# A decoder layer on one core: rows of the product stacks interleaved, and other filler matmuls around the turned maximum

## The chip, the cores and the metric

The kernel runs on one core of a Trainium2 chip. The metric is the time of one execution on the device in microseconds (us). The core has TensorE (PE, with its weight loads as PEld), VectorE (DVE), ScalarE (ACT), GpSimd (POOL) and SyncE (SP), each with its own queue of instructions, and 16 DMA engines that all queues share. They order themselves by semaphores alone.

## What is computed

A post-norm decoder layer on x of 4 x 256 x 256 (elements b, tokens, features), in float32:

```python
qkv = x @ Wqkv.T + b_qkv                       # 16 heads of 16
scores = q @ k.T / sqrt(16) + alibi, causal
x = layernorm(x + (softmax(scores) @ v) @ Wout.T + b_out)
x_dq, w_dq = fp8_quant_dequant(x), fp8_quant_dequant(ctx)   # one amax over the whole tensor each
x = layernorm(x + x_dq @ w_dq + mask)
h = square(relu(x @ ternarize(w_fc)))
x = layernorm(x + h @ ternarize(w_proj))
```

## The kernel before

**Exact scores from bfloat16.** The projection of queries and keys (`project_qk`, L932, eight units of 512 tokens by 128 columns: four of the first two elements, four of the last two) is in float32. ScalarE, VectorE and GpSimd split each value into three bfloat16 parts (L430, L602, L436, L308) in the tile `parts`. Six products of parts (`PRODUCTS`) give a score that is good enough, and a head has only 16 dimensions. So for each of queries and keys the kernel builds a stack: 6 x 16 = 96 rows of products, and above them rows 96 to 101 with the position bias in three parts, ones, and the negated row maximum in three parts. One matmul then contracts the whole stack (99 rows for the maxima, 102 for the scores).

**How the stacks are filled.** SP issues it all (L246): for each element b, for queries and then for keys, one DMA for each product g, which moves one part of 128 partitions x 512 bfloat16 values (1 KB a partition, 128 KB in all) into 16 partitions x 4096 values of the stack. `parts` has the partition 8d + h for dimension d and the head's number h in its half, so that row d of the product takes 8 partitions of the source. These are 48 transfers. Behind those of element 0 the queue holds loads of the natural x, of a bias and of the later weights (L249 to L253). The context (1 MB) and v's weights are loaded from ScalarE's queue, the constant rows of the stacks (three partitions a transfer, 96 KB each) from GpSimd's. TensorE waits for element 0's stacks before the first maxima (`score_max`, L960 to L963), and at the same place for the context's maximum (`ctx_all`), which VectorE takes over the partitions in two steps (L630, a transpose, L635).

**The maxima.** For softmax, scores are first computed with queries on partitions (`score_max`), VectorE reduces them (L648), splits the negated maxima into three parts (L663 to L674, small steps that wait for each other), TensorE transposes them (L985), VectorE copies them to `negm_T`, and ScalarE's queue sends them by a DMA of 12 KB into rows 99 to 101 of the query stack (`send_max`, L442). It goes in halves of 8 heads. `scores` waits for it at pairs 0 and 4 (L974 is the first matmul behind the wait), then ScalarE takes the exponentials (L475), and TensorE multiplies by the values (L1001: float32, four strips of 32 columns of the array side by side). The loop `body` runs the scores of element b beside the maxima of element b + 1, pair by pair. ScalarE sums the absolute weights (L447) before its first exponential. GpSimd adds a bias to the whole residual (L350) at about that time.

**The turned maximum.** After the attention of the last element, a layer norm gives x1 (L728, L731). For the quantisation scale, its largest absolute value is needed over all partitions: VectorE reduces to one column (L807), TensorE transposes that column (L1165), VectorE reduces the row (L809) and works out the scale (L616 to L619), then quantises element by element (L828 to L838). TensorE has nothing to do meanwhile and runs fillers, matmuls whose results nobody reads (`keep_warm`, L922, 128 rows x 256 columns in bfloat16): `WARM_SCALE` = 28 of them ahead of the wait for the maximum, `WARM_QUANT` = 24 between the transpose and the first transpose of quantised values (L1113). Its queue is in program order, so whatever stands behind fillers waits for them.

Of the kernel before, what the change touches and what calls it, by code (L numbers as in the profile page):

```python
# [15 lines left out]
P = 128  # L16
B, S, D, H = 4, 256, 256, 16
HD = D // H
# [12 lines left out]
PRODUCTS = [(0, 0), (0, 1), (1, 0), (1, 1), (0, 2), (2, 0)]  # L31
ROW_BIAS = HD * len(PRODUCTS)
# [16 lines left out]
F1_BANKS = (6, 7, 0, 1)  # L49
# [1 line left out]

WARM_START = 20
WARM_MAXIMA = 4
WARM_SCALE = 28
WARM_QUANT = 24
WARM_TURNED = 4
WARM_UNIT = 10
MAGIC_PAIRS = (2, 3)
# [5 lines left out]
def decoder_kernel(nc, x_nat, x_tr, ctx_in, mask_in, w_qk, b_qk, w_v, b_v, w_out, b_out, w_fc, w_proj,  # L64
                   alibi, out):
    es = ExitStack()
    with es:
        def sb(name, shape, dt=F32):
            return es.enter_context(nc.sbuf_tensor(name, shape, dt))
# [12 lines left out]
        wo = sb("wo", [P, DC, D])  # L82
# [9 lines left out]
        ident = sb("ident", [P, P], BF16)  # L92
        ident_f = sb("ident_f", [P, P])
        ones_f = sb("ones_f", [P, P])
        mask_qk = sb("mask_qk", [P, 2, P], BF16)
# [52 lines left out]
        ps = es.enter_context(nc.psum_tensor("ps", [P, 8, 512], F32))  # L148
# [53 lines left out]
        def cols(b, i, first, count):  # L202

            at = (b * H + i) * S + first
            return slice(at, at + count) if isinstance(b, int) else bass.ds(at, count)
# [26 lines left out]
        @blk_ctx.sync  # L232
        def _(sp):
            xt_v = x_tr.rearrange("(c p) t -> p c t", p=P)
            wqk_v = w_qk.rearrange("(c p) (j n) -> p c j n", p=P, j=4)
            sp.dma_start(wqk[:, :, 0, :], wqk_v[:, :, 0, :]).then_inc(ld["wq0"], 16)
            sp.dma_start(xT[:, :, 0:HALF], xt_v[:, :, 0:HALF]).then_inc(ld["xT0"], 16)
            sp.dma_start(wqk[:, :, 1:4, :], wqk_v[:, :, 1:4, :]).then_inc(ld["wqk"], 16)
            sp.dma_start(xT[:, :, HALF:T], xt_v[:, :, HALF:T]).then_inc(ld["xT1"], 16)


            for b in range(B):
                for qk, stack in ((0, stack_q), (1, stack_k)):
                    for g, pair in sorted(enumerate(PRODUCTS), key=lambda product: product[1][qk]):
                        sp.wait_ge((qk_p0, qk_p1, qk_p2)[pair[qk]], 4 * (b // 2) + 2 * qk + 2)
                        sp.dma_start(stack[HD * g:HD * (g + 1), cols(b, 0, 0, H * S)],  # L246
                                     parts[:, pair[qk], qk, b, :]).then_inc(stacked[b], 16)
                if b == 0:
                    sp.dma_start(x_res[:], x_nat.rearrange("b (c p) n -> p (b c) n", p=P)).then_inc(ld["x"], 16)  # L249
                    sp.dma_start(bo[:], b_out.partition_broadcast(P)).then_inc(ld["bo"], 16)  # L250
                    sp.dma_start(wfc[:], w_fc.rearrange("(c p) n -> p c n", p=P)).then_inc(ld["wfc"], 16)
                    sp.dma_start(wpj[:], w_proj.rearrange("(c p) n -> p c n", p=P)).then_inc(ld["wpj"], 16)
                    sp.dma_start(wo[:], w_out.rearrange("(c p) n -> p c n", p=P)).then_inc(ld["wo"], 16)  # L253
            sp.dma_start(maskb[:], mask_in.rearrange("b a n -> (a b) n").partition_broadcast(P))\
                .then_inc(ld["mask"], 16)


            for b in range(2, B):
                sp.wait_ge(stacked[b], 12 * 16)
                sp.nop().then_inc(stack_ready, 1)  # L260

            out_v = out.rearrange("b (c p) n -> p (b c) n", p=P)
            for n in range(B - 1):
                sp.wait_ge(y_done, 2 * n + 2)
                sp.dma_start(out_v[:, 2 * n:2 * n + 2, :], y_out[:, 2 * n:2 * n + 2, :]).then_inc(stored, 16)
            for k in range(TB - 2, TB):
                sp.wait_ge(y_done, k + 1)
                sp.dma_start(out_v[:, k:k + 1, :], y_out[:, k:k + 1, :]).then_inc(stored, 16)
            sp.wait_ge(stored, 16 * (B + 1))
# [641 lines left out]
        def _(pe):  # L911
            mm = nc.tensor.matmul
# [6 lines left out]
            def keep_warm(count, bank):  # L919

                for n in range(count):
                    mm(ps[:, bank, 0:2 * P], ident[:], mask_qk[:], start=True, stop=True)  # L922
# [20 lines left out]
            for n in range(TB // 2):  # L943
                for i in range(2):
                    k = 2 * n + i
                    for c in range(DC):
                        last = mm(ps[:, n, i * D:(i + 1) * D], xT[:, c, k * P:(k + 1) * P], wv[:, c, :],
                                  start=(c == 0), stop=(c == DC - 1))
# [147 lines left out]
            for i in range(2):  # L1096
                pe.wait_ge(oT_done, B + i)
                for c in range(DC):
                    last = mm(ps[:, BANK_ST + i, 0:D], oT[:, c, i * P:(i + 1) * P], wo[:, c, :],
                              start=(c == 0), stop=(c == DC - 1))  # L1100
# [47 lines left out]
            def back(n):  # L1148
# [11 lines left out]
                        last.then_inc(f2_mm, 1)  # L1160


            keep_warm(WARM_SCALE, F1_BANKS[0])
            pe.wait_ge(x_max, 1)
            nc.tensor.transpose(ps[:, BANK_Y, 0:P], sc[:, 10:11].to_broadcast([P, P]), ident_f[:])\  # L1165
                .then_inc(x_turned, 1)
            keep_warm(WARM_QUANT, F1_BANKS[0])
            for n in range(B + 2):
                if n >= 2:
                    turn_x2(n - 2)  # L1170
# [51 lines left out]
```

## Time and profile before

| | us |
|---|---|
| median of 3 runs | 191.06 (190.32 to 194.9) |
| the profiled execution, its time | 189.84 |
| its span | 187.7 |
| TensorE busy | 144.3 (77%) |
| VectorE busy | 117.6 (63%) |
| ScalarE busy | 84.4 (45%) |
| GpSimd busy | 64.7 (34%) |

How to read it: the span runs from the first to the last event of the profiled execution, and its time is 2.1 us longer. Busy times are sums over the whole span, and stages with different limits are mixed in them. Matmuls overlap each other, and a float32 matmul of the program is two instructions in the trace. Slices of the page are 1/40 of the span, 4.7 us. The granted clock is the share of TensorE's full 2.4 GHz.

### The profile page before, as it was taken

Reading aid. Unit: us, or ns where it says so; the run is one execution under the profiler, and the core shown is the slowest. Engines: PE = TensorE matmul, PEld = TensorE weight load, DVE = VectorE, ACT = ScalarE, POOL = GpSimd, SP = SyncE. Lnnn points to the kernel's source line nnn. Section 1 sums busy time; section 2 is a strip of 40 time slices with the busy share of each in tenths; the row PEclk is TensorE's granted clock in tenths of the full one; section 3 lists DMA queues with packets and bytes.
Section 4 is the critical chain, followed back from the end, with each engine's and each line's share of the span. In section 5 each row is a group of like instructions: output and inputs, shape, how many; then the busy total and the mean of one; then the engine's idle time right before and its main releaser. Section 6 shows DMA issues by size and latency. Waiting matters only on the chain.

```text
span 187.7 us, 3307 instructions
## 1 busy us (share of the span) xinstructions
PE 144.3 (77%) x1116; PEld 98.6 (53%) x1116; DVE 117.6 (63%) x260; ACT 84.4 (45%) x162; POOL 64.7 (34%) x100
## 2 busy tenths in 40 slices
PE   7899920996449299999899988974896597989550
PEld 5347700554238175777687756642684375537440
DVE  0023082538956446995898689696479958666970
ACT  3068020079724244444456357460022344899343
POOL 8507200025830205500200011895030523666663
PEclk9999995599957958999999999998799969999996
DMA  5999999999999700000000000000000000000033
GB/s 136 281 187 75 171 164 220 365 198 178 222 191 212 160 3 3 0 6 3 3 0 3 0 3 3 3 3 0 0 3 0 0 0 0 3 2 0 0 112 112
DMA packets 13828, 14.19 MB, mean 76 GB/s; under 512 B 1532, under 2 KB 12860, under 8 KB 13804
## 3 DMA queue, kind: packets, MB, share of 16 engines
q1 hardware_dynamic: 11632, 12.19, 31.3%
q10 hardware_dynamic: 1816, 1.54, 5.6%
q0 software_dynamic: 368, 0.30, 2.0%
q8 instruction: 7, 0.11, 0.3%
q14 instruction: 5, 0.04, 0.1%
HBM read 6.39 MB, written 1.05 MB: 40 GB/s over the span
## 4 chain that ended last, share of the span: by engine, by line
PE 32%; DVE 18%; DMA 15%; ACT 13%; POOL 10%; issue 7%; SPq 2%; ACTq 1%; DVEq 0%; POOLq 0%
DMA stack_q<-negm_T 7%; PE ps L932 7%; DMA stack_k<-parts 5%; PE ps L960 3%; DVE negm L648 3%; PE ps L1001 3%; PE ps L963 3%; PE ps L974 3%; POOL rstd L330 3%; ACT qk_r L557 3%; DMA xT<-x_tr 3%; ACT qk_t L553 2%; PE ps L975 2%; SPq L246 2%; ACT parts L540 2%
## 5 line engine op out<-in xcount | busy, mean ns | idle before, releaser
L648 DVE TENSOR_REDUCE negm<-ps 128x6 f32<-128x768 f32 x32 | 30.0, 953 | 20.7 <-PE ps L963 12.9
L475 ACT ACTIVATE pT<-ps 128x384 f32<-128x384 f32 x64 | 28.2, 488 | 24.4 <-PE ps L977 24.2
L974 PE MATMUL ps<-mask_kq,ident 128*128 128x256 bf16 x64 | 18.9, 295 | 10.7 <-DMA stack_q<-negm_T 8.4
L960 PE MATMUL ps<-mask_qk,ident 128*128 128x256 bf16 x64 | 19.2, 300 | 6.5 <-DMA stack_k<-parts 6.3
L323 POOL TENSOR_SCALAR ve<-mv 128x2 f32<-128x2 f32 (+1 forms) x13 | 4.6, 351 | 52.7 <-DVE mv L715 52.6
L308 POOL TENSOR_TENSOR parts<-qk_r,parts 128x512 bf16<-128x512 f32 x8 | 9.4, 1186 | 32.1 <-ACT parts L436 32.1
L963 PE MATMUL ps<-stack_k,stack_q 99*128 99x256 bf16 (+1 forms) x64 | 19.0, 297 | 0.0
L975 PE MATMUL ps<-stack_q,stack_k 102*128 102x256 bf16 (+1 forms) x64 | 18.7, 292 | 0.0
L932 PE MATMUL ps<-xT,wqk 128*128 128x512 f32 x32 | 18.0, 711 | 0.6 <-DMA xT<-x_tr 0.6
L427 ACT ACTIVATE qk_t<-ps,bqk 128x512 f32<-128x512 f32 x8 | 5.5, 682 | 25.8 <-PE ps L932 25.8
L922 PE MATMUL ps<-mask_qk,ident 128*128 128x256 bf16 x124 | 16.4, 279 | 0.6 <-DVE x_res L798 0.6
L602 DVE TENSOR_TENSOR qk_r<-qk_t,parts 128x512 f32<-128x512 f32 x8 | 5.5, 688 | 15.7 <-ACT parts L430 13.5
L961 PE MATMUL ps<-stack_k,stack_q 99*128 99x128 bf16 (+1 forms) x64 | 15.1, 237 | 0.0
L974 PEld LDWEIGHTS ps<-mask_kq,ident 128*128 128x128 bf16 x64 | 6.6, 102 | 16.1 <-issue 7.4
L1001 PE MATMUL ps<-pT,v_ones 128*32 128x256 f32 (+1 forms) x256 | 14.2, 343 | 1.0 <-ACT v_ones L493 0.6
L977 PE MATMUL ps<-stack_q,stack_k 102*128 102x128 bf16 (+1 forms) x64 | 14.7, 230 | 0.0
L540 ACT ACTIVATE parts<-x_res,nbias,rstd 128x256 f32<-128x256 f32 x16 | 8.8, 594 | 11.0 <-POOL nbias L335 11.0
L922 PEld LDWEIGHTS ps<-mask_qk,ident 128*128 128x128 bf16 x124 | 12.3, 101 | 2.5 <-issue 1.0
L960 PEld LDWEIGHTS ps<-mask_qk,ident 128*128 128x128 bf16 x64 | 6.8, 106 | 8.9 <-issue 7.6
L932 PEld LDWEIGHTS ps<-xT,wqk 128*128 128x128 f32 x32 | 7.0, 233 | 8.3 <-issue 7.5
L367 POOL TENSOR_TENSOR kv_ctx<-kv_ctx,xT 128x512 f32<-128x512 f32 x4 | 5.2, 1295 | 17.4 <-DVE xT L625 17.4
L1001 PEld LDWEIGHTS ps<-pT,v_ones 128*32 128x32 f32 x256 | 7.1, 112 | 6.6 <-issue 3.5
(130 smaller groups left out, 303.5 us busy)
## 6 DMA issues: line engine op xcount, KB each, us to landing
stack_q<-parts SPq DMA_DIRECT2D x24, 128.0 KB, 6.8
stack_k<-parts SPq DMA_DIRECT2D x24, 128.0 KB, 7.1
xT<-x_tr SPq DMA_DIRECT2D x2, 512.0 KB, 7.9
kv_ctx<-ctx_in ACTq DMA_DIRECT2D x1, 1024.0 KB, 21.7
x_res<-x_nat SPq DMA_DIRECT2D x1, 1024.0 KB, 11.9
y<-parts SPq DMA_DIRECT2D x3, 256.0 KB, 2.1
wfc<-w_fc SPq DMA_DIRECT2D x1, 640.0 KB, 9.8
wpj<-w_proj SPq DMA_DIRECT2D x1, 640.0 KB, 12.3
```

Of the source, the lines that this page charges most:

```text
L475: nc.scalar.activation(pT[:, i % P_SLOTS, :], ps[:, BANK_ST + i % 2, 0:TRI], ACT.Exp)\
L540: nc.scalar.activation(dst[:, k, :], r1[:, k, :], ACT.Identity, bias=nbias[:, u % 2, i:i + 1], scale=rstd[:, u % 2, i:i + 1]).then_inc(sig ...
L648: v.tensor_reduce(negm3[:, 2 * p:2 * p + 2, :], ps[:, bank:bank + 2, 0:TRI].rearrange("p e (a k) -> p e a k", k=P), AX.X, ALU.max, negate= ...
L922: mm(ps[:, bank, 0:2 * P], ident[:], mask_qk[:], start=True, stop=True)
L932: last = mm(ps[:, 4 + n % 4, :], wqk[:, c, j, :], xT[:, c, half * HALF:(half + 1) * HALF], start=(c == 0), stop=(c == DC - 1))
L960: mm(diag(bank), ident[:], mask_qk[:], start=True, stop=False, skip_group_check=True)
L961: mm(ps[:, bank, 0:P], stack_q[0:ROW_MAX, cols(b, i, 0, P)], stack_k[0:ROW_MAX, cols(b, i, 0, P)], start=False, stop=False, skip_group_che ...
L963: last = mm(ps[:, bank, P:TRI], stack_q[0:ROW_MAX, cols(b, i, P, P)], stack_k[0:ROW_MAX, cols(b, i, 0, S)], start=False, stop=True, skip_g ...
L974: mm(diag(bank), ident[:], mask_kq[:], start=True, stop=False, skip_group_check=True)
L975: mm(ps[:, bank, 0:S], stack_k[0:ROWS, cols(b, i, 0, P)], stack_q[0:ROWS, cols(b, i, 0, S)], start=False, stop=False, skip_group_check=True)
L977: mm(ps[:, bank, S:TRI], stack_k[0:ROWS, cols(b, i, P, P)], stack_q[0:ROWS, cols(b, i, P, P)], start=False, stop=True, skip_group_check=Tr ...
L1001: last = mm(ps[32 * j:32 * j + 32, BANK_O, o + k * P:o + S], v_ones[:, k, head(4 * g + j), :], prob[:, 0:S] if k == 0 else prob[:, S:TRI], ...
```

## The change

Two edits. The first gives each product the rows g, g + 6, g + 12, ..., g + 90 of the stack in place of 16g to 16g + 15; number, size, order and queue of the transfers stay. The second replaces the two groups of fillers around the turned maximum. The new ones take 32 or 64 rows (partitions) of the operands each, at the strips 0, 32, 64, 96 or 0, 64, and each strip writes another bank of PSUM. Ahead of the wait for the maximum there are 5 x 4 = 20 in float32, behind the transpose 8 x 2 = 16 of 64 rows and 8 x 4 = 32 of 32 rows in bfloat16.

```diff
-WARM_SCALE = 28
-WARM_QUANT = 24
+WARM_SCALE = 5
+WARM_QUANT = 8
...
-                        sp.dma_start(stack[HD * g:HD * (g + 1), cols(b, 0, 0, H * S)],
+                        sp.dma_start(stack[g:ROW_BIAS:len(PRODUCTS), cols(b, 0, 0, H * S)],
                                      parts[:, pair[qk], qk, b, :]).then_inc(stacked[b], 16)
...
-            keep_warm(WARM_SCALE, F1_BANKS[0])
+            def keep_warm_rows(count, rows, stationary, moving, banks):
+
+                for n in range(count):
+                    for j in range(P // rows):
+                        at = slice(rows * j, rows * (j + 1))
+                        mm(ps[:, banks[j], 0:2 * P], stationary[at], moving[at], start=True, stop=True)
+
+            keep_warm_rows(WARM_SCALE, 32, ident_f, wo[:, 0, :], (0, 1, 2, 3))
             pe.wait_ge(x_max, 1)
...
-            keep_warm(WARM_QUANT, F1_BANKS[0])
+            keep_warm_rows(WARM_QUANT, 64, ident, mask_qk, (0, 1))
+            keep_warm_rows(WARM_QUANT, 32, ident, mask_qk, (0, 1, 2, 3))
```

On TensorE, between the last projection of the attention (L1099) and the first transpose of quantised values (L1113), the order of the program was and is (`ident_f` and `ident` are identity matrices, `wo` the output weights, `mask_qk` the causal mask, `sc` the tile of scalars):

```order
 L1099 MATMUL ps<-wo,oT 128x256 x4
-L922 MATMUL ps<-mask_qk,ident 128x256 x28
-L1165 MATMUL ps<-ident_f,sc 128x128
-L922 MATMUL ps<-mask_qk,ident 128x256 x24
+L1168 MATMUL ps<-wo,ident_f 128x256 x20
+L1172 MATMUL ps<-ident_f,sc 128x128
+L1168 MATMUL ps<-mask_qk,ident 128x256 x48
 L1113 MATMUL ps<-ident,stack_q 128x128 x4
```

The transpose of the maximum stays where it is, with other groups before and behind it. The order on the other engines and on SP's queue is the same as before.

## Rows read from the trace of the kernel before

**Rows 1.** The page's slices: the clock granted to TensorE, the DMA engines' busy share

```profile
PEclk9999995599957958999999999998799969999996
DMA  5999999999999700000000000000000000000033
```

**Rows 2.** The chain that ended last: start us, us, what

```profile
23.07 9.78 DMA stack_k<-parts
47.08 7.14 DMA stack_q<-negm_T
60.00 5.61 DMA stack_q<-negm_T
```

**Rows 3.** Timeline of SP's queue: start us, us, engine line operation

```profile
32.82 3.95 SPq L246 DMA_DIRECT2D stack_q<-parts  x6
53.52 3.87 SPq L246 DMA_DIRECT2D stack_k<-parts  x6
```

**Rows 4.** DMA issues: KB each, median us from issue to landing

```profile
stack_k<-parts SPq DMA_DIRECT2D x24, 128.0 KB, 7.1
stack_k<-alibi POOLq DMA_DIRECT2D x1, 96.0 KB, 14.9
y<-parts SPq DMA_DIRECT2D x2, 128.0 KB, 1.7
```

**Rows 5.** Windows of 2 us: us, PE, PEld, DVE, ACT, POOL, PEclk, DMA, GB/s

```profile
14.00:16.00 2.00, 2.00 (x7) 1.14 (x6) 0.86 (x2) 1.97 (x5) 1.32 (x2) 1.00 1.13 64
34.00:36.00 2.00, 2.00 (x9) 1.30 (x8) 1.80 (x3) 0.00 (x0) 0.00 (x0) 0.50 1.04 370
52.00:54.00 2.00, 0.00 (x0) 0.00 (x0) 1.90 (x4) 0.00 (x0) 1.41 (x1) 0.50 1.16 183
```

**Rows 6.** Timelines of VectorE, ScalarE and GpSimd, 24 to 52 us

```profile
24.00 2.29 DVE L630 TENSOR_REDUCE sc<-kv_ctx 128x1 f32<-128x2048 f32 x1 [6.21 <-DMA kv_ctx<-ctx_in]
28.60 0.28 DVE L635 TENSOR_REDUCE sc<-ps 128x1 f32<-128x128 f32 x1
43.65 0.17 DVE L663 TENSOR_TENSOR negm<-negm 128x8 f32<-128x8 f32 x1
46.97 2.72 DVE L648 TENSOR_REDUCE negm<-ps 128x6 f32<-128x768 f32 x3
48.91 4.50 POOL L350 TENSOR_TENSOR x_res<-x_res,bo 128x2048 f32<-128x2048 f32 x1
49.72 3.72 DVE L663 TENSOR_TENSOR negm<-negm 128x8 f32<-128x8 f32 x1
51.16 0.18 ACT L447 ACTIVATION_READ_ACCUMULATOR pT<-wpj 128x1 f32 x1
```

**Rows 7.** Sends of the maxima at L442, two stretches: duration, first and last start

```profile
L442 ACTq DMA_DIRECT2D stack_q<-negm_T x2: 786/786/787, 71.8 to 81.0; - x2
L442 ACTq DMA_DIRECT2D stack_q<-negm_T x2: 757/764/772, 89.6 to 98.5; - x2
```

**Rows 8.** TensorE's timeline around the turned maximum

```profile
134.91 3.22 PE L922 MATMUL ps<-mask_qk,ident 128*128 128x256 bf16 x28 [0.61 <-DVE x_res L798]
138.28 0.32 PE L1165 MATMUL ps<-ident_f,sc 128*128 128x128 f32 x1 [0.15 <-DVE sc L807]
138.44 2.78 PE L922 MATMUL ps<-mask_qk,ident 128*128 128x256 bf16 x24
142.46 0.40 PE L1113 MATMUL ps<-ident,stack_q 128*128 128x128 bf16 x4 [1.23 <-DVE stack_q L838]
```

**Rows 9.** TensorE's timeline: a packed group, a float32 projection

```profile
61.58 0.86 PE L1001 MATMUL ps<-pT,v_ones 128*32 128x256 f32 x16 [0.43 <-ACT v_ones L493]
103.47 1.99 PE L1031 MATMUL ps<-wo,oT 128*128 128x256 f32 x8
```

**Rows 10.** Windows of 1 us, columns as in rows 5

```profile
149.00:150.00 1.00, 0.00 (x0) 0.00 (x0) 1.00 (x5) 0.72 (x2) 0.24 (x1) 1.00 0.00 0
150.00:151.00 1.00, 0.58 (x3) 0.58 (x4) 0.07 (x1) 0.37 (x1) 0.76 (x3) 0.72 0.00 0
```

## The prediction

> **What bounds the kernel now.** I read the page's slices first. The DMA line stands at 9 from the second slice to the 14th, that is to about 65 us, and at 0 from there to the last two slices [rows 1]. So there are two stretches: 65 us in which transfers may be the limit, and 120 us of computation in which they can't be. The chain of waits agrees: the DMA pieces above 5 us in it, other than the first load, are three, and all are writes into the stacks, 9.78, 7.14 and 5.61 us [rows 2]. Whatever comes off them comes off the end, since from 65 us on nothing but engines is left, and their work is a fixed list.
>
> Why are they slow? SP's timeline shows the stack transfers of elements 1 to 3 issued back to back from 32.82 to 57.39 us, 36 of them, four rows such as the two that I show [rows 3]: 24.57 / 36 = 0.68 us each for 128 KB, 190 GB/s. Each lands about 7 us after its issue, where an output transfer of the same size on an empty queue lands in 1.7 us [rows 4]. So some 5 us of the 7 are a queue. The windows say what the engines can do [rows 5]: 370 GB/s at 34 to 36 us, where the natural x and the weights come in, each over 128 partitions; 183 GB/s at 52 to 54 us, where each transfer goes to 16 neighbouring partitions; and 64 GB/s at 14 to 16 us, while the constant rows go to three partitions each (96 KB in up to 14.9 us [rows 4]). The fewer partitions a transfer writes, the lower the rate. Pieces are 1 KB in the x load and in the stack transfers alike, so the size isn't it. That the source is SBUF in the one and DRAM in the other is not excluded; it is the first rival.
>
> **The change at SP's L246.** Nothing is added or removed: 48 transfers, the same source, bytes and pieces. Product g goes to partitions g, g+6, ... g+90 in place of 16g to 16g+15, so each transfer is spread over rows 0 to 95. The matmuls contract the same rows in another order, at no cost.
>
> [...]
>
> How fast can it get? Below: no change, 0.68 us each. Above: SP issues six in 3.85 to 3.97 us when it isn't held up [rows 3], 0.64 us each, 203 GB/s, so SP becomes the limit at once. The total rate hardly rises (36 × 0.04 = 1.4 us). What goes is the queue: a transfer should land after 2 to 4 us rather than 7. I take 3, nearer to the unloaded row. Three waits use that latency.
>
> Step A, the first product stack. TensorE waits until 32.85 us for the last transfer of element 0, issued at 23.07 [rows 2]. At a latency of 3 it lands at 26. Next comes the context: VectorE takes its maximum from 24.00, and the turned maximum at 28.60 to 28.88, which TensorE also waits for [rows 6]. New end 28.9 at the latest, or up to 2 us earlier if the context load too lands sooner. Gain 4.0; bounds 0 and 6.
>
> Step B, from there to the first send of maxima at 47.08, is engines' work and moves as a whole: no gain.
>
> Step C, that send. It lands after 7.14 us, at 54.22, and scores start [rows 2]. With a latency of 3 they could start at 50.1 (times on the old scale). But ScalarE sums the weights until 51.34, and VectorE's L663, 0.17 us of work in its earlier call, takes 3.72 us, to 53.44, exactly as GpSimd's L350 ends (48.91 + 4.50 = 53.41) [rows 6]: the two hold each other. VectorE then needs five more small steps of some 0.2 us, to 54.5, and before two further reductions (2.72 / 3 = 0.91 us each) and a copy no second send can go, so not before 56.6. So the send at 60.00 moves to about 57: gain 3.0 where the latency alone would give 4.1. Bounds 0 and 3.3.
>
> Step D, the second send, 5.61 us, landing at 65.61. TensorE is idle before it [rows 2], and the clock granted after it is 5 tenths in the slice from 65.7 to 70.4 [rows 1], which is 1.2 GHz. From this send to the one of the next element's first half it takes 71.8 - 60.0 = 11.8 us; the same piece of work later, undisturbed, is 89.6 - 81.0 = 8.6 [rows 7]. The excess is 3.2, and I take 3.1 of it, since the send would now fall under transfers with a short queue; the bounds are 0 and 3.2.
>
> Sum of the transfers: 4.0 + 3.0 + 3.1 = 10.1 us; at most 6 + 3.3 + 3.2 = 12.5. Of the constants, the masks, the outputs and the loop over elements nothing changes.
>
> **The change at the fillers.** Before the maximum, 28 fillers run from 134.91 to 138.13, and the turned maximum follows at 138.28, released by VectorE [rows 8]: they just fit, with 0.15 us to spare. Now 20 float32 matmuls run on strips of 32 rows. A float32 matmul is two instructions in the trace (L1031: 8 for 4 calls, 1.99 us, 0.25 each for 256 columns at full clock [rows 9]), so 40 instructions. If strips run one after the other that is 10.0 us, 6.6 past the place of the transpose. If four run side by side, the nearest row is L1001, four strips of columns: 16 instructions in 0.86 us [rows 9], of which half have 128 columns, so 12 of full length, 0.072 each; 40 × 0.072 = 2.9 us, and they end in time. Weight loads are the doubt: for L1001 they are 32 columns wide, here 128. I take 0.4 us lost, near the packed row. Of the transposed maximum's chain nothing else changes.
>
> Behind it, 24 fillers of 0.115 us (3.22 / 28) end at 141.22, 1.24 us before the first value transpose at 142.46, which VectorE releases [rows 8]. Now 48 bfloat16 ones: in series 48 × 0.115 = 5.5 us from 138.44, 1.5 past 142.46; packed by the same ratio of 0.072 / 0.25, 1.6 us, so they end near 140.1 and leave TensorE idle for 2.4 us. That cover might be too short: at 150.28 or so the clock fell to 1.2 GHz (0.72 in that window) after a window in which TensorE did nothing [rows 10]. A unit's chain has about a microsecond of TensorE in it, so a fall costs 1 to 2 us over two units. I put in 0.2 as its share.
>
> [...]
>
> **The sum.** The profiled execution took 189.84 us (span 187.7, and 2.1 around it). 189.84 - 10.1 + 0.6 = 180.3. The median of the runs is 191.06, 1.2 above the profiled one, so 181.5.
>
> **Rivals.** First, the transfers stay as they are, because what slows them is reading SBUF or SP's issue and not the partitions written. For it: SP's 0.64 us each is nearly the whole 0.68, so the rate alone doesn't prove that the engines are behind. Against it: the 5 us of standing queue, and the 64 GB/s of the three-partition stretch. Then 191 ± 1. Chance 0.12.
>
> Second, the transfers get better only by half: the queue of the first stretch (14 us with the constant rows in the way) doesn't drain, since SP refills at 0.64 what the engines take at, say, 0.6. Latency 5: A gives 2, C 2, D 1.5, in all 5.5, so 186. Chance 0.17.
>
> Third, the strips run in series or wait for their weights: up to 6.6 + 1.5 = 8.1 us back; with the gain of the transfers, 180.9 + 8.1 = 189. If only the loads do, the price is a part of it, and 182 to 185 is the result. Chance of the whole price 0.06.
>
> Fourth, the other side: the same 8.1 us of strips in series, at the place before and behind the turned maximum, with transfers that give nothing: 191 + 8.1 = 199. It decides as soon as strips cost more than the three waits give, and it is slower by over 2% where the waits give less than 4.3 us. Chance 0.04.
>
> Fifth, the clock falls near 142 us after the shorter cover: 1 to 2 us, 183. Chance 0.11. My forecast keeps 0.50.
>
> **The numbers.** Faster by over 2% means below 187.2, slower above 194.9; this is about what a measurement of this kernel tells from no change (its three runs lie 190.32 to 194.9). Faster: the forecast, the fifth, the second nearly whole: 0.78. Within 2%: the first and the third: 0.16. Slower: 0.06, the fourth and a little of unknown. The range from 177 (all upper bounds: 191 - 12.5 = 178.5, and a microsecond from a warm clock after D) to 190 leaves out most of the first rival and the fourth.
>
> **What would show it.** Right: the transfers of the stacks land after 2 to 4 us; the chain no longer has three DMA pieces above 5 us; TensorE starts its first maxima near 29 us; the second send goes near 53 us and the third near 61; L663 still takes over 3 us; from there on every time is about 10 us earlier; the fillers end before the maximum comes. Wrong: landings that stay at 7 us, a new gap at 138 - 10 = 128 us before the transpose, or a granted clock of 0.5 behind it.

## The result, and the profile after

The changed kernel takes 183.05 us (median of 10 runs, 181.53 to 184.65), the kernel before 190.53 (187.28 to 199.48) in the same comparison. The ratio is 0.971, 95% interval 0.964 to 0.978; it lies nearer to 1 than the ratio of the medians, 0.961, since a kernel's disturbed runs, over 1.5% above its quickest, are left out of every ratio here. Two later comparisons of the same two kernels gave ratios of 0.960 (0.951 to 0.969) and 0.950 (0.926 to 0.973). So the change makes the kernel 3 to 5% faster, and the runs of the kernel before are spread far wider than those after. The profiled execution took 179.89 us, its span 178.0, both 9.7 to 10 us under the one before; it is quicker than all ten timed runs, so it flatters.

The page of the changed kernel, slices of 4.45 us (granted clock, DMA busy share, GB/s):

```profile
PEclk9999995799759999999999999996997899999998
DMA  5799999999997000000000000000000000000033
GB/s 164 243 220 75 182 241 310 321 232 237 239 222 218 10 3 4 3 4 3 0 3 0 3 0 6 4 0 0 4 0 0 0 0 4 0 2 0 4 118 118
```

and from its list of DMA issues (KB each, median us to landing):

```profile
stack_q<-parts SPq DMA_DIRECT2D x24, 128.0 KB, 5.5
stack_k<-parts SPq DMA_DIRECT2D x24, 128.0 KB, 5.0
```

The transfers end near 57 us and not 65 ([rows 1]), and a stack transfer lands after 5.0 to 5.5 us, not 7 ([rows 4]). Four more profiles of this layout and queue (below) have medians of 5.2 to 6.0, and `e1_rows_only` has 6.9 and 6.3. The rate in the slices that hold stack transfers alone is 222 to 239 GB/s (the 10th to the 12th); in the kernel before, the same three slices have 178 to 222:

```profile
GB/s 136 281 187 75 171 164 220 365 198 178 222 191 212 160 3 3 0 6 3 3 0 3 0 3 3 3 3 0 0 3 0 0 0 0 3 2 0 0 112 112
```

The new rate is more than SP's issue supplies (203 GB/s), so the queue does drain, but slowly. SP issues the last 36 in 24.3 us, as good as the 24.6 of before. What moved is where this stretch starts, 28.97 and not 32.82 us, since SP was held up for less time at the five loads ahead of it (5.3 us, 9.1 before). The chain shows the same three waits, in the order of [rows 2]:

```profile
22.96 6.07 DMA stack_k<-parts
42.79 5.93 DMA stack_q<-negm_T
54.77 3.45 DMA stack_q<-negm_T
```

The first is shorter by 3.7 us, the second by 1.2, the third by 2.2. TensorE's timeline around the turned maximum, answering to [rows 8]:

```profile
126.14 2.44 PE L1168 MATMUL ps<-wo,ident_f 32*128 32x256 f32 x40 [0.61 <-DVE x_res L798]
129.50 0.32 PE L1172 MATMUL ps<-ident_f,sc 128*128 128x128 f32 x1 [0.92 <-DVE sc L807]
129.76 2.03 PE L1168 MATMUL ps<-mask_qk,ident 64*128 64x256 bf16 x48
133.69 0.40 PE L1113 MATMUL ps<-ident,stack_q 128*128 128x128 bf16 x4 [1.90 <-DVE stack_q L838]
```

Strips run side by side: 40 instructions in 2.44 us, 0.061 each, where one of 128 rows takes 0.25 ([rows 9]). Both groups end here before what follows them is ready, with 0.9 and 1.9 us of idleness.

### The profile page after: what moved, and what is told of

It reads as the page before. It is cut to its first block, busy times and chain, and to the rows that moved or that the text cites. A ratio compares the mean times of both kernels' runs of the same rounds, so it can differ in the third digit from the quotient of the medians.

```text
span 178.0 us, 3379 instructions
## 1 busy us (share of the span) xinstructions
PE 138.1 (78%) x1152; PEld 95.1 (53%) x1152; DVE 118.6 (67%) x260; ACT 84.3 (47%) x162; POOL 64.2 (36%) x100
## 4 chain that ended last, share of the span: by engine, by line
PE 28%; DVE 21%; ACT 14%; DMA 13%; POOL 11%; issue 8%; SPq 3%; ACTq 1%; DVEq 0%; POOLq 0%
DMA stack_q<-negm_T 5%; PE ps L932 5%; DMA wqk<-w_qk 4%; DVE negm L648 4%; DMA stack_k<-parts 3%; POOL rstd L330 3%; ACT qk_r L557 3%; PE ps L960 3%; PE ps L963 3%; PE ps L974 2%; ACT qk_t L553 2%; PE ps L1001 2%; ACT parts L540 2%; SPq L246 2%; PE ps L1031 2%
## 5 line engine op out<-in xcount | busy, mean ns | idle before, releaser
L974 PE MATMUL ps<-mask_kq,ident 128*128 128x256 bf16 x64 | 18.2, 285 | 7.4 <-DMA stack_q<-negm_T 5.1
L960 PE MATMUL ps<-mask_qk,ident 128*128 128x256 bf16 x64 | 18.6, 291 | 4.2 <-DMA stack_k<-parts 3.9
L963 PE MATMUL ps<-stack_k,stack_q 99*128 99x256 bf16 (+1 forms) x64 | 18.5, 290 | 0.0
L975 PE MATMUL ps<-stack_q,stack_k 102*128 102x256 bf16 (+1 forms) x64 | 18.1, 283 | 0.0
L932 PE MATMUL ps<-xT,wqk 128*128 128x512 f32 x32 | 15.8, 629 | 1.5 <-DMA wqk<-w_qk 1.2
L1001 PE MATMUL ps<-pT,v_ones 128*32 128x256 f32 (+1 forms) x256 | 13.5, 331 | 1.0 <-ACT v_ones L493 0.5
L540 ACT ACTIVATE parts<-x_res,nbias,rstd 128x256 f32<-128x256 f32 x16 | 8.8, 593 | 10.1 <-POOL nbias L335 10.0
L922 PE MATMUL ps<-mask_qk,ident 128*128 128x256 bf16 x72 | 11.1, 297 | 0.0
L1156 PE MATMUL ps<-wpj_t,stack_k 128*128 128x256 f16 x80 | 9.1, 273 | 1.9 <-DVE stack_k L865 1.9
L399 POOL TENSOR_SCALAR stack_k<-qk_r 128x512 f16<-128x512 f32 x10 | 8.6, 860 | 5.4 <-ACT qk_r L557 5.4
L932 PEld LDWEIGHTS ps<-xT,wqk 128*128 128x128 f32 x32 | 6.1, 205 | 8.1 <-issue 6.1
L481 ACT ACTIVATE o_raw<-ps 128x512 f32<-128x512 f32 x8 | 4.8, 597 | 11.1 <-PE ps L1001 11.1
```

The costliest lines, as they stand in the source:

```text
L540: nc.scalar.activation(dst[:, k, :], r1[:, k, :], ACT.Identity, bias=nbias[:, u % 2, i:i + 1], scale=rstd[:, u % 2, i:i + 1]).then_inc(sig ...
L932: last = mm(ps[:, 4 + n % 4, :], wqk[:, c, j, :], xT[:, c, half * HALF:(half + 1) * HALF], start=(c == 0), stop=(c == DC - 1))
L960: mm(diag(bank), ident[:], mask_qk[:], start=True, stop=False, skip_group_check=True)
L963: last = mm(ps[:, bank, P:TRI], stack_q[0:ROW_MAX, cols(b, i, P, P)], stack_k[0:ROW_MAX, cols(b, i, 0, S)], start=False, stop=True, skip_g ...
L974: mm(diag(bank), ident[:], mask_kq[:], start=True, stop=False, skip_group_check=True)
L975: mm(ps[:, bank, 0:S], stack_k[0:ROWS, cols(b, i, 0, P)], stack_q[0:ROWS, cols(b, i, 0, S)], start=False, stop=False, skip_group_check=True)
```

## The experiments

Each kernel was timed beside the kernel before on the same chip; kernels of one group can also be set beside each other.

### The two parts apart

`e1_rows_only` is the kernel before with the new line at L246 and nothing else.

```diff
-                        sp.dma_start(stack[HD * g:HD * (g + 1), cols(b, 0, 0, H * S)],
+                        sp.dma_start(stack[g:ROW_BIAS:len(PRODUCTS), cols(b, 0, 0, H * S)],
```

> The interleaved rows with the fillers of before. Theory (the transfers into the stacks give all of the gain): the whole gain of the change, 5 to 8 us under the kernel before, the third send of maxima near 62 us as in the changed kernel. Rival (part of the gain comes from the shorter fillers): 1 us or more slower than the changed kernel.

`e2_fillers_only` is the changed kernel with that line turned back. `a1_again` is the changed kernel itself.

> The strip fillers with the adjacent rows of before. Theory: same as before within 1 us; the 40 float32 fillers take 2.4 us, the 48 others 2.0. Rival (fillers give or cost): more than 1.5 us either way.

> The changed kernel again, beside the two parts on the same chip. The parts should add up: gain of this one = gain of the rows + gain of the fillers, within 1 us. Rival (the parts interact by the clock): they miss each other by over 1.5 us.

Measured: rows alone 183.24 us (ratio 0.965, 0.959 to 0.971), both parts 183.44 (0.960, 0.951 to 0.969), the kernel before 191.00. The rows alone give all of it, as far as these runs tell, and the new fillers add nothing that can be told. The fillers alone came to 193.56 us, with six runs from 186.69 to 198.62 against 188.35 to 196.66 of the kernel before, so nothing can be said of them to within the 1 us that was expected, nor whether the two parts add up; the third send of e1's profile (66.5 us) wasn't at 62 either, but neither was a1's (66.0). What is telling is that execution of e2 which was profiled, a long one of 198.6 us. Its page and its chain:

```profile
GB/s 183 269 134 107 153 129 202 364 158 143 154 150 144 159 147 40 3 3 3 3 3 0 3 0 3 6 3 0 0 3 0 0 0 3 0 0 2 3 107 107
```

```profile
22.42 11.17 DMA stack_k<-parts
47.61 10.82 DMA stack_q<-negm_T
63.98 11.89 DMA stack_q<-negm_T
```

The same transfers into adjacent partitions as in the kernel before, and here only at 143 to 159 GB/s; the three waits are 11 us each in place of 9.8, 7.1 and 5.6. So the adjacent rows have no fixed price: their rate differs from one execution to another, and with it the end. A long execution by itself doesn't show which is the cause; `e7_hold_adjacent`, below, has both rates in one execution.

### The transfers by themselves

`m1_layouts` computes nothing of the layer and leaves all of it out. It issues transfers of 1 MB in pieces of 1 KB, each after the last has landed.

```diff
+            sp.dma_start(dst[:, 0:2048].rearrange("p (r n) -> p r n", n=256), s).then_inc(done, 16)
+            sp.wait_ge(done, 16)
...
+            sp.dma_start(rows(0, 1), s).then_inc(done, 16)
...
+            sp.dma_start(rows(0, 6), s).then_inc(done, 16)
...
+                sp.dma_start(piece(g, 0, 6), src[:, 0, :][:, 0:256]).then_inc(mixed[1], 16)
```

> Transfers alone, computing nothing of the layer: 1 MB in pieces of 1 KB, each after the one before has landed, from SBUF and from DRAM, into 128 partitions, 16 adjacent ones, and 16 at steps of 2, 4, 6 and 8; then 12 of 128 KB from two queues, adjacent and interleaved. Theory (partitions written decide): from either source 128 partitions take 3 to 4 us, 16 adjacent ones 9 to 12 us, 16 at step 6 half of that. Rival (reading SBUF decides): from SBUF every layout takes 5 us or more, also into 128 partitions, and from DRAM 16 adjacent ones take the 3 to 4 us of 128.

SP's and ScalarE's queues in its timeline (start us, us of the issue). From one start to the next is the time of one transfer, as each waits for the one before. L40 and L42 write 128 partitions, L44 and L46 16 adjacent ones, L48 and L50 16 at step 6, L52 at step 2, L54 at 8, L56 at 4; `src` is SBUF, `x` DRAM. L60 and L64 are SP's half of the small ones, adjacent and then interleaved, and L74 is ScalarE's half of both:

```profile
17.96 0.73 SPq L40 DMA_DIRECT2D dst<-src  x1
23.05 0.45 SPq L42 DMA_DIRECT2D dst<-x  x1
28.62 0.63 SPq L44 DMA_DIRECT2D dst<-src  x1
41.06 0.35 SPq L46 DMA_DIRECT2D dst<-x  x1
53.18 0.58 SPq L48 DMA_DIRECT2D dst<-src  x1
60.39 0.63 SPq L50 DMA_DIRECT2D dst<-x  x1
67.73 0.59 SPq L52 DMA_DIRECT2D dst<-src  x1
74.75 0.57 SPq L54 DMA_DIRECT2D dst<-src  x1
82.01 0.56 SPq L56 DMA_DIRECT2D dst<-src  x1
89.38 20.48 ACTq L74 DMA_DIRECT2D dst<-src  x12
89.42 4.27 SPq L60 DMA_DIRECT2D dst<-src  x6
105.91 4.26 SPq L64 DMA_DIRECT2D dst<-src  x6
115.22 0.37 SPq L66 DMA_DIRECT2D y<-dst  x1
```

128 partitions: 5.1 us from SBUF, 5.6 from DRAM. 16 adjacent: 12.4 from SBUF, 12.1 from DRAM. Step 6: 7.2 and 7.3. The theory's numbers were too low (3 to 4, 9 to 12 and half of that), and SBUF into 128 partitions took over 5 us, as the rival had it. But DRAM took 5.6 as well, and 12.1 into 16 adjacent partitions, where the rival had 3 to 4. So the source makes half a microsecond at most (5.1 against 5.6, 12.4 against 12.1, 7.2 against 7.3); that ends one half of the first rival, and `e1_rows_only` the other, since it gained with SP's issue unchanged. Steps 2, 8 and 4 take 7.0, 7.3 and 7.4, as long as step 6, so for a single transfer the spread over 96 rows isn't what helps either. Over the whole 12.4 us the adjacent transfer has 84 GB/s. In its steady part it runs at 98 (columns: those of [rows 5], of which the last two are the DMA share and GB/s), and the mixes below at 109 and 210:

```profile
34.00:36.00 2.00, 0.00 (x0) 1.00 1.13 98
94.00:96.00 2.00, 0.00 (x0) 1.00 1.16 109
110.00:112.00 2.00, 0.00 (x0) 1.00 1.17 210
```

Why four steps as different as 2 and 8 take the same time is not shown.

The mix of twelve 128 KB transfers from two queues took 16.5 us with adjacent rows and 9.3 us interleaved, at 109 and 210 GB/s in their steady parts. That is the surprise: from an idle start even transfers to six different places run at 109, though the kernel before got 190 out of adjacent rows too. The patterns differ in one point: here two queues go through the six places in the same order, in the kernel it is one queue. `e7_hold_adjacent`, below, takes that difference away.

### Another layout in the kernel

`e5_step2` is the changed kernel with product g on every second row of a block of 32:

```diff
-                        sp.dma_start(stack[g:ROW_BIAS:len(PRODUCTS), cols(b, 0, 0, H * S)],
+                        first = 2 * HD * (g // 2) + g % 2
+                        sp.dma_start(stack[first:first + 2 * HD - 1:2, cols(b, 0, 0, H * S)],
```

> The changed kernel with products in pairs: product g on every second of 32 rows (rows 32 (g div 2) + g mod 2 + 2 d). In the transfers alone step 2 took the same 7.0 us a MB as step 6. [...] Rival (it is the spread over all 96 rows that helps, since several transfers are in flight and different products must not meet): half the gain or less.

180.97 us, six runs 175.95 to 182.37, against 189.29 of the kernel before on that chip: a gain of the full size by the medians, with no sign of the rival, though its runs are spread over 6.4 us. The changed kernel didn't run in that group, so a difference of a microsecond between the two was not tested.

### What the sends wait for

`e3_hold` is the changed kernel with

```diff
             for b in range(B):
+                if b >= 2:
+                    sp.wait_ge(mrows, 16 * (b - 1))
                 for qk, stack in ((0, stack_q), (1, stack_k)):
```

> The changed kernel, but SP holds the stacks of element 2 back until the first send of maxima has landed and those of element 3 until the second has. Theory (the sends take 5 to 6 us because they queue behind transfers that nobody needs yet): the first send lands after 2 to 4 us and not 6, the second after 2 to 3, and the kernel is 1 to 4 us faster than the changed one. Rival (a send of 24 pieces of 512 bytes on three engines takes that long by itself, or the wait after it is set by something else): no gain, or a loss where element 2's stacks come late.

179.14 us against 189.29 (0.955, 0.947 to 0.963). It ran again as `h2_hold` beside the changed kernel, `a2_again`:

> The changed kernel, beside three variants on one chip, as their base. Theory: 180 to 184, 3 to 5% under the kernel before.

> The kernel with elements 2 and 3 held back, again, now beside the changed kernel on the same chip. Theory (the sends waited behind transfers that nobody needed yet): 1 to 4 us faster than the changed kernel. Rival: within 1 us of it.

`a2_again` 181.27 us (177.84 to 183.76), `h2_hold` 179.23 (178.64 to 180.60), the kernel before 194.62. The hold is about 2 us faster by the medians and narrower, but the two quickest runs of the changed kernel (177.84 and 179.55) lie in or below the hold's range, and the ratios to the kernel before are the same (0.950, interval 0.926 to 0.973, and 0.953, 0.944 to 0.962). So a gain in the whole time is not shown; the shorter waits are. In its profile the first send no longer queues. The first row is ScalarE's queue, the second TensorE's timeline in `e3_hold`:

```profile
42.65 1.40 ACTq L444 DMA_DIRECT2D stack_q<-negm_T  x1
```

```profile
44.97 0.27 PE L976 MATMUL ps<-mask_kq,ident 128*128 128x256 bf16 x1 [0.26 <-DMA stack_q<-negm_T]
```

2.3 us from issue to the first score, in place of 6.1 in the changed kernel (42.79 to 48.85) and 7.3 in the one before. In the profile of `h2_hold` it is 2.3 again (44.20 to 46.52). So a send takes about 2 us by itself, its issue included, and the rest of those waits was a queue.

The same hold with adjacent rows, `e7_hold_adjacent`:

```diff
-                        sp.dma_start(stack[g:ROW_BIAS:len(PRODUCTS), cols(b, 0, 0, H * S)],
+                        sp.dma_start(stack[HD * g:HD * (g + 1), cols(b, 0, 0, H * S)],
```

> The rows of before (16 adjacent partitions) with the hold and the new fillers. Theory (two separate things, the rate into the stacks and the queue ahead of the sends): faster than the kernel before by 2 to 6 us, since the sends land soon after a queue of one element; slower than the hold with interleaved rows by 3 us or more, since the first stacks and element 1's come at the old rate. Rival (the hold alone does what the layout does): within 1 us of the interleaved hold.

194.57 us, against 194.62 of the kernel before by the medians, and a ratio of 1.034 (1.024 to 1.045), so it is no faster by either; 15 us slower than the hold with interleaved rows. A miss for the expected gain, and a telling one. Its page and two windows:

```profile
GB/s 143 288 172 88 183 157 286 305 200 97 112 118 106 56 124 113 145 3 3 3 3 3 0 3 0 6 3 0 0 3 0 0 0 3 0 0 2 3 109 109
```

```profile
40.00:42.00 2.00, 2.00 (x10) 0.91 (x9) 1.28 (x3) 1.56 (x4) 0.94 (x2) 1.00 1.15 220
52.00:54.00 2.00, 0.88 (x10) 0.65 (x8) 1.73 (x7) 0.29 (x1) 0.31 (x1) 0.96 1.19 119
```

and the sends in its chain:

```profile
55.52 9.26 DMA stack_q<-negm_T
71.00 7.71 DMA stack_q<-negm_T
```

Element 1's transfers, right behind the loads of whole tensors, run at 166 to 220 GB/s in the windows from 38 to 44 us. Then the queue runs dry, and those of elements 2 and 3 come at 111 to 122 once they are under way, close to the 109 of the transfers by themselves. So one execution has both rates, with one queue and the same code. The first send lands in time. The second and the third go when the transfers of elements 2 and 3, let go by the send before, are on their way at that low rate, and wait behind them for 9.3 and 7.7 us. In the kernel before, all these transfers follow the loads without a break, and run at 143 to 222 GB/s by the slices of its profile and of that of `e2_fillers_only`.

### The fillers

`e4_no_fillers`, and `n2_no_fillers` beside the changed kernel, have both counts at 0:

```diff
-WARM_SCALE = 5
-WARM_QUANT = 8
+WARM_SCALE = 0
+WARM_QUANT = 0
```

> The changed kernel without either group of fillers around the turned maximum. Theory (the new fillers keep TensorE's clock up through the quantisation, and cost nothing): 1 to 3 us slower than the changed kernel, with a granted clock of 0.5 from the turned maximum through the first unit. Rival (they hold nothing that matters): same within 1 us.

> No fillers around the turned maximum, again beside the changed kernel. Theory (they keep the clock up at no cost): 1 to 3 us slower than the changed kernel. Rival (they hold nothing that matters, as the first look suggests: the clock was low for one unit, and the time no longer): within 1 us.

179.65 us in the first group, between the hold (179.14) and step 2 (180.97). In the second group 183.17 (179.77 to 185.41) against 181.27: 1.9 us slower by the medians, with runs that overlap and ratios of 0.962 (0.944 to 0.980) and 0.950 (0.926 to 0.973). The traces weaken that. TensorE in `n2_no_fillers`:

```profile
134.18 0.61 PE L1113 MATMUL ps<-ident,stack_q 128*128 128x128 bf16 x4 [3.86 <-DVE stack_q L838]
...
136.30 2.34 PE L922 MATMUL ps<-mask_qk,ident 128*128 128x256 bf16 x10
```

The granted clock is 0.50 in every window from 130 to 138 us (a filler every 0.213 us and not 0.109, ten in 2.34 us and not 1.25), as the theory said. But from the reduction ahead of the turned maximum (L807) to the end of the span it is 179.0 - 129.57 = 49.4 us here and 178.2 - 128.72 = 49.5 in `e4_no_fillers`, against 48.7 and 49.9 in two profiles of the changed kernel (178.0 - 129.29, 179.4 - 129.49). So the fillers save a microsecond at most; a smaller effect stays open.

They can also cost. In the profile of `a2_again` the clock was low when they began (0.50 in every window from 124 to 130 us), and the first group took 4.29 us and not 2.44:

```profile
126.34 4.29 PE L1168 MATMUL ps<-wo,ident_f 32*128 32x256 f32 x40 [0.61 <-DVE x_res L798]
130.56 0.33 PE L1172 MATMUL ps<-ident_f,sc 128*128 128x128 f32 x1
```

The maximum was ready at 129.65, so the transpose stood behind the fillers for 0.9 us. From L807 to the first L838, whose result L1113 waits for, it is 4.51 us there, 3.65 in the profile of the changed kernel, 3.64 in `a1_again`, and 3.86 and 3.87 without fillers.

## Why the prediction was right or wrong

**The place and the mechanism were right.** All of the gain comes from the stack transfers (`e1_rows_only`), and they were slow by the partitions they write (`m1_layouts`: the same time from either source, 12.4 against 5.1 us). The forecast, 181.5 us, lies at the lower edge of the runs: its gain was 9.5 us, and the measured one is 7.5 by the medians and 5.5 by the ratio. The second rival's mechanism, a queue that drains too slowly behind SP's issue (latency 5), is what the trace shows. Its 186 us was a wrong sum: at a latency of 5 the first stack would land at 28.07, still ahead of the context's maximum at 28.88, so A would have given its whole 4.0 and not 2, and the rival 184. The result, 183.05, lies between the two, nearer to the rival.

Of the signs named in advance, the landings of 2 to 4 us didn't come; two pieces above 5 us stayed in the chain, and in `a1_again` and `e1_rows_only` all three. The second send went at 54.77 (near 53 was expected), the third at 61.64 (near 61).

**The step that failed is the latency of 3 us**, in "What goes is the queue". It was right that SP's issue would be the limit, at 203 GB/s, and that the engines would be quicker (they reach 220 to 240); that was my estimate, as no row showed a rate of interleaved rows. It was wrong that the queue would therefore be gone when the sends come. The five loads between elements 0 and 1, 2.7 MB, fill the queue at about 24 to 29 us, and it only shrinks by the difference of those rates, 20 to 40 GB/s. So stack transfers landed after 5.0 to 5.5 us. `e3_hold` takes the queue away from the first send and gets 2.3. It doesn't reach the wait for the first stack (6.05 us there, 6.07 in the changed kernel), which comes before those loads; what holds that one was not tested.

In the profile the sum came out by luck: A, C and D give 3.8 + 0.9 + 5.0 = 9.7 us where 4.0 + 3.0 + 3.1 = 10.1 was forecast, as D's excess made up for C.

**Step A**, first stack: predicted 4.0 us, measured 32.85 - 29.03 = 3.8. The latency was 6.07 and not 3, so TensorE waits for the stack still and not for the context's maximum, which came 1.5 us earlier than before. The right size came partly by luck: the loss of latency was made good by what I had set aside. In `a1_again` the stack landed at 30.07, 2.8 us earlier than before.

**Step C**, first send: predicted 3.0 us. The second send moved from 60.00 to 54.77, 5.2 us, of which 4.3 are the shift that was there at the first send; C gave 0.9. With a latency of 5.93 scores start at 48.85 (TensorE idle since 45 us), the granted clock is 0.5 there, and TensorE's slow pairs, not VectorE, hold the second send:

```profile
48.00:50.00 2.00, 1.15 (x7) 0.92 (x8) 1.86 (x5) 0.34 (x1) 1.13 (x1) 0.50 0.99 222
```

With the queue gone the step is worth what I had worked out: from the first to the second send it is 52.22 - 42.65 = 9.6 us in `e3_hold`, 12.0 in the changed kernel and 12.9 before, a gain of 3.3 against my 3.0. The hold of L663 by GpSimd's L350 is there as expected (3.73 us in the changed kernel).

**Step D**, second send: predicted 3.1 us. In the first profile it was 10.2 - 5.2 = 5.0, as the third send went at 61.64 and not 71.83. But in `a1_again`, with the same code, it went at 66.04, 10.2 us after its second send (55.85) and not 6.9. The windows tell why, first of the changed kernel, then of `a1_again`:

```profile
60.00:62.00 2.00, 2.00 (x30) 1.38 (x28) 1.93 (x5) 1.22 (x3) 0.00 (x0) 1.00 0.00 0
```

```profile
62.00:64.00 2.00, 2.00 (x14) 1.57 (x13) 0.54 (x1) 0.64 (x3) 0.00 (x0) 0.50 0.00 0
```

In one, TensorE was idle for a microsecond ahead of these scores (3.45 us of latency) and the granted clock stayed at 1.00; in the other it was idle for 2.75 (latency 5.15) and the clock fell to 0.50, 14 matmuls in 2 us and not 30. The other profiles agree: after 1.0 to 1.9 us of idleness at this place the clock stayed (`a2_again`, `e4_no_fillers`, `n2_no_fillers`), after 2.65 it fell (`e1_rows_only`). I had priced the latency and the clock together by one excess of 3.2; the clock's part was won after 1.0 to 1.9 us of idleness and lost after 2.65 and 2.75, and the wait changes from one execution to the next. The two profiled executions of interleaved rows in which the clock fell here took 184.03 and 184.67 us, the other seven 178.72 to 181.38. So this is probably a part of why the median is above the first profile.

**The fillers**: I took 0.6 us lost. In the first profile and in `a1_again` it was 0 in front of the transpose, in `a2_again` 0.9: 40 float32 instructions in 2.44 us (predicted 2.9; 10.0 in series), but 4.29 when the clock was low, a case that my sum left out; the 48 others in 2.03 (predicted 1.6; 5.5 in series). The third and the fourth rival, strips in series, are out. The fifth, a clock that falls after the shorter cover, did happen in the first profile (10 fillers at 135.22 took 2.12 us, the granted clock 0.50 from 136 us on) and not in `a1_again` (1.25), with the same 1.90 us of idleness in both, and the stage as a whole was 0.9 us shorter than before in spite of it, 48.7 against 49.6.

**What the prediction didn't see** is that the adjacent layout's 190 GB/s wasn't a rate of its own but one case among rates from 98 to 222. I took the upper bound for the gain from one profile; an execution of the kernel before that runs at 150 GB/s has more to gain.

**Readings that were off** and change nothing in the sum: the 36 transfers are six rows of six, not four (five take 3.85 to 3.97 us, one 4.84); the DMA line stands at 9 to the 13th slice, and the 14th has 7; by the 0.72 in its window the clock near 150 us fell at 150.44 and not 150.28. What the traces show for the 2.4 and 1.2 GHz is a filler of 256 columns every 0.109 us at a granted clock of 1.00 (L922 from 134.91 us, before) and every 0.213 us at 0.50 (`n2_no_fillers` from 136.3 us), 2.35 and 1.20 columns a ns.

## What to carry to other kernels

For a transfer into few partitions, try rows at a step in place of adjacent ones: here the steps 2, 4, 6 and 8 took 7.0 to 7.4 us a MB and adjacent rows 12.4, and a matmul's sum over the rows doesn't mind their order. Quicker transfers do little for a small urgent one behind them while the queue is refilled nearly as fast as it is emptied (the first send went from 7.14 to 5.93 us): hold back what nobody needs yet (two lines; here the first send landed in 2.3 us and not 6.1, while a gain in the whole time wasn't shown), but only once the bulk transfers keep their rate when the queue runs dry (in `e7_hold_adjacent` they fell to 111 to 122 GB/s, and the sends took 9.3 and 7.7 us). Put a latency's gain and the clock's gain into separate terms: here the clock stayed at 1.00 after 1.0 to 1.9 us of idleness at the second send and fell to 0.50 after 2.65 and 2.75.

## What the runs showed of the hardware

Transfers into 16 adjacent partitions run at 98 GB/s alone (`m1_layouts`) and at 109 to 122 when several to different places start from an idle queue (`m1_layouts`, `e7_hold_adjacent`), yet at 143 to 222 when they follow bulk loads without a break (before, `e2_fillers_only`, `e7_hold_adjacent`). Why is not shown. The steps 2, 4, 6 and 8 take the same time (7.0 to 7.4 us a MB, against 12.4 adjacent; `m1_layouts`). And matmuls on four strips of 32 rows run side by side: 40 float32 instructions in 2.44 us at a granted clock of 1.00 (the changed kernel) and in 4.29 at 0.50 (`a2_again`).
